# One dequantised block per attention unit, and loads placed elsewhere, in a gated cross-attention and 4-bit FFN kernel

## The edit

Each pair's blocks stand in its units: `D0` moves out of the opening stage with `V0` to `V3` into unit 0, and so on; unit 6 holds `D6` and `D7`. The last pair's three blocks stand in its units 0, 1 and 2, in place of all three in the opening stage. The load of the activations of the pair after next is issued behind a pair's sixth block, in place of at the next pair's start. The third down tile's load is issued ahead of the last store of the attention's result, in place of behind it. In the prologue, TensorE's transpose of the group indices comes two steps later (`y`) and VectorE's work on them one step later (`Z`). `TAIL_OF` gives the parts of a key head's fourth head a new order, so that for `j == 2` one 128-wide transpose stands in place of two.

```diff
@@ -36,6 +36,7 @@
 PAIRS = BATCH // 2
 QT = 3
 TAIL = 32
+TAIL_OF = (1, 2, 0)
 INTER = 1376
 NT = (INTER + P - 1) // P
 LAST_N = INTER - (NT - 1) * P
@@ -68,21 +69,21 @@
 
 PRO_STEPS = """
     k0 H0 H1 H2 H3 k1 K0 k2 K1 q0 K2 q1 Q0.0 q2 Q0.1 v0 Q0.2 v1 v2 q3 q4 q5 z Q1.0
-    q6 q7 Z Q1.1 q8 q9 q10 q11 o6 o7 o8 o9 o10 o11 Q1.2 S8 E8 R8 o0 o1 o2 S9 o3 o4 o5 E9""".split()
+    q6 q7 y Q1.1 Z q8 q9 q10 q11 o6 o7 o8 o9 o10 o11 Q1.2 S8 E8 R8 o0 o1 o2 S9 o3 o4 o5 E9""".split()
 PAIR_STEPS = """
-    V0 V1 R1 V2 D0 V3 L
-    P0 Q2.0 S2 D1 O0 A E2 R2 Q2.1
-    P1 Q2.2 S3 D2 O1 E3 Y0 R3
-    P2 Q3.0 Q3.1 S4 D3 O2 E4 Y1 R4
-    P3 Q3.2 H0 S5 D4 O3 E5 Y2 R5
-    P4 H1 H2 S6 H3 D5 O4 E6 Y3 R6
-    P5 Q0.0 Q0.1 S7 D6 O5 E7 Y4 R7 Q0.2
-    P6 K0 K1 D7 K2 O6 P7 Y5 O7 S8 Y6 Q1.0 E8 Q1.1 Y7 R8 Q1.2 S9 E9""".split()
+    V0 V1 R1 V2 V3 L
+    P0 Q2.0 S2 D0 O0 A E2 R2 Q2.1
+    P1 Q2.2 S3 D1 O1 E3 Y0 R3
+    P2 Q3.0 Q3.1 S4 D2 O2 E4 Y1 R4
+    P3 Q3.2 H0 S5 D3 O3 E5 Y2 R5
+    P4 H1 H2 S6 H3 D4 O4 E6 Y3 R6
+    P5 Q0.0 Q0.1 S7 D5 O5 E7 Y4 R7 Q0.2
+    P6 K0 K1 D6 K2 O6 P7 Y5 O7 D7 S8 Y6 Q1.0 E8 Q1.1 Y7 R8 Q1.2 S9 E9""".split()
 LAST_STEPS = """
-    V0 V1 R1 D0 V2 D1 V3 D2
-    P0 Q2.0 S2 O0 E2 R2 Q2.1 N0
-    P1 Q2.2 S3 O1 E3 Y0 R3 N1 T0
-    P2 Q3.0 Q3.1 Q3.2 S4 O2 E4 Y1 R4 T1
+    V0 V1 R1 V2 V3
+    P0 Q2.0 S2 D0 O0 E2 R2 Q2.1 N0
+    P1 Q2.2 S3 D1 O1 E3 Y0 R3 N1 T0
+    P2 Q3.0 Q3.1 Q3.2 S4 D2 O2 E4 Y1 R4 T1
     P3 X0 X1 S5 O3 E5 Y2 R5 X2 X3 W0
     P4 S6 g0 O4 E6 Y3 R6 W1
     P5 S7 u0 O5 E7 Y4 R7 N2
@@ -438,14 +439,13 @@
                         sp.dma_start(x1n[:, 2 * k:2 * k + 2], x1_scratch[2 * k:2 * k + 2].rearrange("m p d -> p m d")).then_inc(x1_in[k], 16)
                     load_gu(0)
                     load_gu(1)
-                elif i > 0:
-
-                    sp.wait_ge(ring_full, ring.first)
-                    load_next(i)
                 for g in range(FIRST_BLOCK[i], FIRST_BLOCK[i] + BLOCKS_IN[i]):
                     store_block(g)
                     if g + 2 < BLOCKS:
                         raw_block(g + 2)
+                    if i + 2 < PAIRS and g == FIRST_BLOCK[i] + 5:
+                        sp.wait_ge(ring_full, ring.done("H3"))
+                        load_next(i + 1)
                 if last:
                     sp.wait_ge(w_out, 16 * BLOCKS)
                     sp.wait_ge(ring_full, ring.done("Q3.2"))
@@ -453,6 +453,7 @@
                     load_d(1)
                     load_gu(2)
                     load_gu(3)
+                    load_d(2)
                 for b in range(2):
                     sp.wait_ge(ring_free, ring.done(f"Y{UNITS - 2 + b}"))
                     sp.dma_start(x1_scratch[i * 2 + b], xres[:, b]).then_inc(x1_out, 16)
@@ -472,7 +473,8 @@
             sp.wait_ge(h_done, GU_EARLY)
             load_res(0)
             for n in range(GU_EARLY, NT):
-                load_d(n)
+                if n > GU_EARLY:
+                    load_d(n)
                 if n + W_EARLY < NT:
                     load_gu(n + W_EARLY)
             for hf in range(2):
@@ -632,7 +634,7 @@
                         act.wait_ge(ring_full, done)
                         o, b = ring_bank(bank)[0:HD].rearrange("p (h q) -> p h q", h=GROUP), int(job[1]) % 2
                         for j in range(QT):
-                            nc.scalar.activation(oT[HD:P, b, HIGH, j], o[TAIL * j:TAIL * (j + 1), GROUP - 1], ACT.Copy)
+                            nc.scalar.activation(oT[HD:P, b, HIGH, j], o[TAIL * TAIL_OF[j]:TAIL * (TAIL_OF[j] + 1), GROUP - 1], ACT.Copy)
                         nc.scalar.activation(oT[0:HD, b, HIGH], o[:, 0:QT], ACT.Copy).then_inc(ring_high, 1)
                     elif job[0] in "kvq":
                         dst, t = {"k": wkT, "v": wvT, "q": wqT}[job[0]], int(job[1:])
@@ -898,7 +900,7 @@
                     o = ps_ring[0:HD, ring.bank(f"O{u}")].rearrange("p (h q) -> p h q", h=GROUP)
                     hi, lo = oT[:, b, HIGH].bitcast(F32), oT[:, b, LOW]
                     for j in range(QT):
-                        nc.vector.tensor_tensor(lo[HD:P, j], o[TAIL * j:TAIL * (j + 1), GROUP - 1], hi[HD:P, j], ALU.subtract)
+                        nc.vector.tensor_tensor(lo[HD:P, j], o[TAIL * TAIL_OF[j]:TAIL * (TAIL_OF[j] + 1), GROUP - 1], hi[HD:P, j], ALU.subtract)
                     nc.vector.tensor_tensor(lo[0:HD], o[:, 0:QT], hi[0:HD], ALU.subtract).then_inc(ring_free, 1)
 
                 def add_projection(u):
@@ -1081,7 +1083,11 @@
                         for b in range(DC):
 
 
-                            at = (kv * GROUP + QT) * HD + j * TAIL - HD
+                            if j == QT - 1:
+                                at = (kv * GROUP + j) * HD
+                                op = nc.tensor.transpose(bank[:, b * P:(b + 1) * P], wo_raw[:, b, at:at + P], ident[:])
+                                continue
+                            at = (kv * GROUP + QT) * HD + TAIL_OF[j] * TAIL - HD
                             nc.tensor.transpose(bank[:, b * P:(b + 1) * P], wo_raw[:, b, at:at + P], ident[:])
                             at = (kv * GROUP + j) * HD
                             op = nc.tensor.transpose(bank[0:HD, b * P:(b + 1) * P], wo_raw[:, b, at:at + HD], ident[:])
@@ -1151,7 +1157,7 @@
                     op.then_inc(ring_full, 1)
 
                 for step in steps:
-                    if step == "z":
+                    if step == "y":
                         pe.wait_ge(gi_rows, 1)
                         nc.tensor.transpose(ps_pt[:, 0, 0:2 * DC + NT], gidx_f[:], ident[0:2 * DC + NT, 0:2 * DC + NT]).then_inc(gi_columns, 1)
                     elif step[0] == "X":
```

## What the kernel has to compute

```python
def reference(x, ctx, g_xattn, g_ffn, Wq, Wk, Wv, Wo, gate, up, down):
    # x, ctx: (8, 128, 512) float32; 16 heads of 96, 4 key heads, 4 heads to a key head
    x = x + tanh(g_xattn) * xattn(layernorm(x), ctx, Wq, Wk, Wv, Wo)
    return x + tanh(g_ffn) * ffn(layernorm(x), gate, up, down)

def xattn(latents, context, Wq, Wk, Wv, Wo):
    hidden = concatenate([context, latents], axis=1)          # 256 keys a sequence
    q, k, v = latents @ Wq.T, hidden @ Wk.T, hidden @ Wv.T    # split into heads
    return softmax(q @ k.T / sqrt(96)) @ v @ Wo.T             # heads put together before Wo

def dequant(qweight, scales, qzeros, g_idx):                  # eight 4-bit values in an int32
    w = (qweight[:, None, :] >> shifts & 15).reshape(-1, N)
    z = (qzeros[:, :, None] >> shifts & 15).reshape(G, -1) + 1
    return (w - z[g_idx]) * scales[g_idx]

def ffn(x, gate, up, down):                                   # 512 -> 1376 -> 512
    return (silu(x @ dequant(*gate)) * (x @ dequant(*up))) @ dequant(*down)
```

## Where the time went without the edit

| | before |
|---|---|
| time, median of 3 runs | 600.85 us (596.2 to 602.54) |
| the profiled execution's own time | 600.2 us |
| its span in the profile | 598.4 us |
| TensorE matmuls busy | 549.1 us (92%) |
| VectorE busy | 357.4 us (60%) |
| ScalarE busy | 265.7 us (44%) |
| GpSimd busy | 138.5 us (23%) |
| granted TensorE clock, mean of the span | 0.969 |
| transposes of the output weight, L1085 and L1087 | 96, busy 12.3 + 12.2 us |

### Profiler output for the unedited kernel

The page is one execution under the profiler, slowest core; times in us unless marked ns, Lnnn a source line. Parts: engine busy times, 40 slices in busy tenths (PEclk is TensorE's granted clock), DMA queues, the critical chain, the costliest instruction groups (busy, mean ns, idle before and its releaser), DMA issues. The chain is left out here.

```text
span 598.4 us, 8440 instructions
## 1 busy us (share of the span) xinstructions
PE 549.1 (92%) x3113; PEld 476.3 (80%) x3113; DVE 357.4 (60%) x701; ACT 265.7 (44%) x712; POOL 138.5 (23%) x199
## 2 busy tenths in 40 slices
PE   7879889999969999989999449999999999999997
PEld 6769878988958888978879448787778887888885
DVE  4666598976678976699865249956744431311112
ACT  3645466763556763557644125766333321111110
POOL 1001445541445541455511413311000000000000
PEclk9989989999979999999999859999989999999999
DMA  9966966845757844746724911350443300300001
GB/s 233 266 238 261 346 229 233 291 160 184 253 212 228 292 135 180 255 167 230 246 89 175 346 59 36 111 170 1 156 126 108 95 15 0 141 0 1 0 1 70
DMA packets 38550, 94.87 MB, mean 159 GB/s; under 512 B 4392, under 2 KB 14650, under 8 KB 36078
## 3 DMA queue, kind: packets, MB, share of 16 engines
q1 hardware_dynamic: 32494, 53.83, 27.7%
q10 hardware_dynamic: 2160, 23.59, 11.3%
q0 software_dynamic: 3856, 16.91, 7.9%
HBM read 75.32 MB, written 19.07 MB: 158 GB/s over the span
## 5 line engine op out<-in xcount | busy, mean ns | idle before, releaser
L516 POOL TENSOR_SCALAR probs<-probs,rsums 128x256 f32<-128x256 f32 x128 | 62.5, 502 | 162.5 <-DVE rsums L892 162.5
L1136 PE MATMUL ps_ring<-pT,v_sb 128*96 128x512 f32 x192 | 53.6, 417 | 32.1 <-DVE pT L937 32.1
L1047 PE MATMUL ps_ring<-hT,wqT 128*128 128x256 f32 x576 | 79.1, 291 | 1.1 <-DVE wqT L745 1.1
L1047 PEld LDWEIGHTS ps_ring<-hT,wqT 128*128 128x128 f32 x576 | 74.4, 197 | 2.6 <-DVE wqT L745 1.3
L1149 PE MATMUL ps_ring<-woT,oT 128*128 128x512 f32 x288 | 72.9, 398 | 0.0
L1018 PE MATMUL ps_ring<-x2T,wgu 128*128 128x512 f32 (+1 forms) x288 | 68.0, 390 | 1.3 <-DVE wgu L838 1.3
L1136 PEld LDWEIGHTS ps_ring<-pT,v_sb 128*96 128x96 f32 x192 | 30.8, 169 | 45.6 <-issue 21.9
L1149 PEld LDWEIGHTS ps_ring<-woT,oT 128*128 128x128 f32 x288 | 54.8, 193 | 12.5 <-DVE qT L746 0.2
L1018 PEld LDWEIGHTS ps_ring<-x2T,wgu 128*128 128x128 f32 (+1 forms) x288 | 53.1, 186 | 13.2 <-issue 1.5
L635 ACT ACTIVATE oT<-ps_ring 32x128 fp32r<-32x128 f32 x96 | 25.6, 267 | 83.7 <-PE ps_ring L1136 83.0
L646 ACT ACTIVATE probs<-ps_scores,negmax 128x256 f32<-128x256 f32 x128 | 58.4, 468 | 8.2 <-DVE negmax L887 8.2
(11 more groups left out here) (115 smaller groups left out, 905.8 us busy)
## 6 DMA issues: line engine op xcount, KB each, us to landing
woT<-wo_scratch ACTq DMA_DIRECT2D x15, 1536.0 KB, 7.7
wo_scratch<-woT SPq DMA_DIRECT2D x4, 1536.0 KB, 6.4
wgu_scratch<-dq_q SPq DMA_DIRECT2D x16, 344.0 KB, 4.3
st_gu<-wgu_scratch SPq DMA_DIRECT2D x20, 256.0 KB, 4.4
wo_raw<-in_L_xattn_Wo_dram SPq DMA_DIRECT2D x1, 3072.0 KB, 16.3
dq_q<-_L_ffn_gate_qweight_dram SPq DMA_DIRECT2D x8, 344.0 KB, 4.3
dq_q<-in_L_ffn_up_qweight_dram SPq DMA_DIRECT2D x8, 344.0 KB, 4.1
dq_q<-_L_ffn_down_qweight_dram SPq DMA_DIRECT2D x10, 256.0 KB, 3.2
```

The lines of the kernel that those rows point to most:

```text
L516: op = nc.gpsimd.tensor_scalar(probs[:, u % 2, h], probs[:, u % 2, h], rsums[:, u % 2, h:h + 1], 1.0, ALU.mult, ALU.mult)
L1047: op = nc.tensor.matmul(dst, stationary(a, c), moving(b, c), start=(c == 0 and n == 0), stop=(c == DC - 1 and n == len(PASSES) - 1))
L1136: op = nc.tensor.matmul(bank[0:HD], v_sb[:, pa, block_, kv * HD:(kv + 1) * HD], pT[:, pb, t], start=(t == 0 and n == 0), stop=(t == 1 and ...
```

## On the chip

Change in run time: -5.5%.

| | before | after |
|---|---|---|
| time, median of 5 runs each | 600.59 us (596.2 to 602.54) | 566.3 us (565.66 to 570.25) |
| the profiled execution's own time | 600.2 us | 570.25 us |
| its span in the profile | 598.4 us | 568.4 us |
| TensorE matmuls busy | 549.1 us (92%) | 540.1 us (95%) |
| VectorE busy | 357.4 us | 357.6 us |

The ratio of after to before is 0.9451, with a 95% interval of 0.9401 to 0.9502: 34.3 us less. VectorE does the same work. What fell is TensorE's idle time (49.3 us of the span before, 28.3 us after) and its busy time, by 9.0 us with 16 matmuls fewer, at a higher mean clock. An execution that took over 1.5% longer than the fastest of its kernel is left out of the ratios and their intervals, not out of the medians.

What follows compares the result with a forecast made beforehand. The prediction took the kernel as bound by TensorE, busy 549.1 of 598.4 us, with idle time and lowered clock to win. Its terms, 16 + 2 + 8 + 4 + 2 - 4 = 28 us, gave 573 us, between 562 and 586 us.

Steps and rivals of the forecast that it cites:

- the last pair's opening: Start of the last pair: three blocks run back to back ahead of unit 0; the whole 16.1 us wait taken back.
- the first three pairs: Openings of pairs 1 and 2: block 0 leaving returns idle time and clock, 8 us; unit 6's two blocks cost 1 us.
- the prediction's step: Last pair's start: VectorE waits for the third block's fetch, behind the first block's store; 12.12 us store, 3.38 us fetch.
- prologue: Before the pairs: 16 of 96 transposes go at 0.25 us each, plus a 1.9 us index-row wait; 4 us counted.
- third down tile: Third down tile's load: issuing it earlier ends a 2.1 us wait; 2 us.
- The last pair's term: Last pair: 16 us of wait and about 2 us of clock won, 3 us possibly lost to blocks in its units.
- The way to a slower kernel: Unit 6, three pair boundaries: VectorE waits for its second block's fetch or gather, 36 us, about 609 us; slower, chance 0.03.

## Afterwards

### Why the prediction was right, and where it was lucky

The main cause of the 34.3 us is the last pair's opening: with its three dequantised blocks put back there, and nothing else, the kernel took 585.22 us in place of 566.3, and TensorE waited 18.8 us at that pair's first attention product. The prediction, 573 us, named that opening as the largest part, and its range of 562 to 586 us held the time, 6.7 us below the forecast. What it had by halves is why TensorE waits there; what it had too small is mainly the first three pairs.

**Why that wait is so long.** The prediction said: the third block's fetch can only follow the landing of the first block's store, and VectorE stands in that wait. This is half of it. The profile's chain names the store and the fetch because they ended last; VectorE's own waits, 10.84 us for the second block's gather and then 6.43 us for the fetch, show two transfers side by side. With two blocks in the opening and the third out of the way, no fetch was waited for, and TensorE still waited 11.3 us; the kernel took 579.9 us. So the prediction's step explains 7.5 of 18.8 us, and the gather the rest, as far as one execution of each shows. Both transfers stand in the same traffic: seven loads of 2.5 MB are issued just ahead. With these loads behind the first store the wait fell to 10.9 us and the kernel took 578.09 us, with three blocks in the opening. What keeps the gather slow without them, 8.6 us to landing, stays open.

The gather is not faster after the change. One took 13.1 us to land and nobody waited for it, since the block that needs it stands a unit further on. The change hides these transfers; it removes none. The Trainium skill says the same as a rule, in "DMA: Bandwidth & Descriptors", section "Rules for kernel authors": issue a transfer early, compute, and wait on its semaphore late. This case's traces agree, with 13.1 us hidden after the change and 12.6 us waited for with the blocks put back.

**The terms of the sum.** Each part's own worth is what the kernel lost with that part alone put back:

| part | predicted | measured |
|---|---|---|
| last pair: the wait, the clock, less 3 us for its units | 16 + 2 - 3 = 15 us | 18.9 us |
| first three pairs, less 1 us for unit 6 | 8 - 1 = 7 us | 12.1 us |
| prologue | 4 us | 4.0 us |
| third down tile | 2 us | 4.4 us |
| sum | 28 us | 39.4 us; all parts together 34.3 us |

The first mis-sized term is the first three pairs. It was set by what TensorE lost in the openings of pairs 1 and 2, and left pair 0 out; with the blocks put back, three pairs had such waits, 2.8, 4.0 and 3.5 us, and each was followed by a stretch at a lowered clock. The second is the down tile: the 2.1 us wait was right, the 1.7 us that its twelve matmuls take longer behind the wait was left out.

The last pair's term was about right. Between the two profiled executions its opening gave 16.2 us and its eight units took 0.9 us back, 15.3 us against the 15 us predicted; the 18.9 us belong to a wait of 18.8 us in place of 16.1 us. The 0.9 us is two terms in one, as the stretches from the pair's first attention product to its second, and from there to its eighth, show, first before and then after:

```profile
352.00:362.20 10.20, 9.00 (x50) 7.98 (x51) 7.29 (x18) 5.59 (x18) 3.19 (x6) 0.75 0.07 20
362.20:414.60 52.40, 49.88 (x286) 41.74 (x287) 41.32 (x84) 32.26 (x93) 13.40 (x23) 1.00 0.27 91
```

```profile
325.10:334.00 8.90, 6.80 (x53) 6.23 (x52) 7.54 (x20) 5.59 (x18) 3.80 (x6) 1.00 1.03 376
334.00:388.60 54.60, 51.41 (x286) 42.86 (x287) 43.69 (x88) 32.26 (x93) 16.75 (x26) 0.97 0.35 116
```

Each line gives a stretch in us from the span's start, its length, the busy time of five engines and, third from the end, the granted clock. The first stretch is 1.3 us shorter after the change, at a clock of 1.00 in place of 0.75; the second is 2.2 us longer, with the three blocks in the units. The prediction had 2 us for the clock and 3 us for the blocks.

The prologue's 4 us came out by luck. The busy times of two alternating lines, 12.3 and 12.2 us, were added to 0.25 us a transpose, and of the 4 us for transposes and the 1.9 us wait only 4 were counted. But consecutive transposes overlap: in the timeline they start 0.109 us apart at the full clock, so 16 of them are worth 1.7 us. The rest lies in the 1.9 us wait for the index rows and in a lowered clock: with the old prologue the twelve matmuls behind that wait took 2.93 us at a clock of 0.50, and the transposes behind a later wait of 2.35 us started 0.21 us apart at 0.54. After the change twelve such matmuls took 1.70 us, and a wait of 2.23 us ahead of the transposes was followed by a clock of 1.00; why is not shown.

The parts together gave 5.1 us less than the four parts one by one. The intervals of these times reach 2.5 to 4.5 us to either side, so noise alone could make this. The traces point the same way: with only the last pair's blocks put back the wait there was 18.8 us, against 16.1 us in the kernel before, and with only the first three pairs' blocks put back pair 2 took 20.5 us from its first attention product to its third, against 18.3 us before; that is 2.7 and 2.3 us, in one execution each.

**The way to a slower kernel** was that unit 6, with two blocks, would make VectorE wait for the second. No such wait is in any trace. What VectorE does wait for, in all six traces that have the blocks of pairs 0 to 2 in their new places, is a block's fetch in units 4 and 5, 0.8 to 5.1 us at a time. In the slowest of the five executions after the change, where the fetch followed a store of 11.07 us, this cost TensorE 3.4 us in pair 1; of the five other traces, three show TensorE waits of 0.3 us at most behind such a fetch, and two lost 3.4 and 2.0 us. The earlier load of the next activations, a part of the change, was not tried by itself; neither the trace before nor the one after shows a wait for those loads.

### What to carry to other kernels

Where an engine works through steps in order, look for steps whose transfers were issued just ahead of them, and put unrelated steps in between: a 13 us gather cost 11 us of TensorE's time in one place and nothing a unit later. Read the waiting engine's own waits beside the chain that ended last, since the chain shows one of several transfers that run side by side, and removing that one uncovers the next. And count a wait on TensorE with the slower matmuls behind it: 2.1 us here cost 3.8 us.

### What the runs showed of the hardware

- Issuing a transfer can itself take long. With the last pair's blocks back in the opening, SyncE needed 9.87 us to issue four loads of 256 KB (two of them 3.60 and 5.01 us; from issue to landing the four took 14.6 us in the median), and a store that was ready stood behind them for 6.9 us (320.4 to 327.31 us). With those loads issued later, the store left at once. After the change the four took 9.64 us, too. The Trainium skill, in "DMA: Bandwidth & Descriptors", section "Issuing engines are not separate DMA queues", calls the time to issue a transfer usually small beside the transfer. In this stretch the measurement differs: the longest issue took 5.01 us beside those 14.6 us.
- In the last pair after the change one gather of 512 KB took 13.1 us to land, beside the other loads, and the next, of 384 KB, 4.4 us. The fit in the Trainium skill, "DMA: Bandwidth & Descriptors", section "Anatomy of one DMA — SWDGE (gpsimd) path", 2.0 us and the bytes at 436 GB/s, gives estimates of 3.2 and 2.9 us: the quiet one is 1.5 us above it, the crowded one at four times it.
